# Attention outputs in two PSUM banks by turns, gates in other banks, weights split by halves, and new instruction orders

### What does this kernel compute?

```python
# x (64,128,128), ctx (64,77,128); per core 8 items of the 64
x = x + cross_attention(layernorm(x), ctx)     # 16 heads of width 8, softmax over 77 keys, biases
f = layernorm(x)
g = sigmoid(f @ gate_w.T)                      # 16 experts, the top 4 kept and normalised
hin, vin = f @ e_win, f @ e_vin                # 16 experts of width 64
routed = sum over experts of (silu(hin) * vin * combine) @ e_wout
shared = (silu(f @ ws_in) * (f @ vs_in)) @ ws_out   # width 128
x = x + routed + shared
```

### What does the change do?

Items 2, 4 and 6 put their attention outputs in `acc_ps`, the others stay in `pv_ps`; the reciprocal's buffer is doubled, and `attend` of an item waits for the residual of the item two before it (item 1 still waits for that of item 0, and item 2 for the values that were in its bank). The turned tokens and gates of group 0 move from `acc_ps` to `front`, its turned combination weights from `acc_ps` to a half of `score_ps`, and the waits of what uses those banks next follow. The splits of the three weight arrays, of 1,152 columns each, become six of 576. All four engines get another order; TensorE's has two more warm-up steps (19 for 17) and no other step added or removed.

```diff
--- before.py
+++ after.py
 PE_ORDER = """
 warm:0 warm:1 warm:2 warm:3 warm:4 warm:5 warm:6 warm:7 warm:8
-warm:9 turn_k:0 warm:10 warm:11 warm:12 project_k:0 project_k_direct:0 warm:13 turn_q:0
-warm:14 warm:15 warm:16 project_v:0 project_q_direct:0 project_q:0 project_v:1 turn_k:1 score:0
-project_k:1 project_v:2 score:1 project_v:3 turn_max:0 score:2 output_bias:0 shifted:0 shifted:1
-turn_q:1 score:3 shifted:2 turn_k:2 project_q:1 turn_max:1 attend:0 shifted:3 shifted:4
-project_v:4 shifted:5 project_k:2 project_out:0 attend:1 turn_q:2 project_v:5 score:4 project_q:2
-turn_k:3 score:5 project_out:1 project_v:6 turn_q:3 project_k:3 turn_max:2 score:6 project_q:3
-shifted:6 shifted:7 score:7 project_v:7 shifted:8 turn_max:3 score:8 attend:2 shifted:9
-shifted:10 score:9 shifted:11 project_out:2 score:10 turn_max:4 turn_ffn:0 attend:3 shifted:12
-shifted:13 score:11 shifted:14 project_out:3 score:12 turn_max:5 attend:4 shifted:15 shifted:16
-score:13 shifted:17 project_out:4 turn_max:6 score:14 attend:5 shifted:18 turn_ffn:1 score:15
-shifted:19 shifted:20 project_out:5 gate:0 turn_max:7 attend:6 shifted:21 shifted:22 hidden:0
-shifted:23 project_out:6 turn_comb:0 attend:7 hidden:1 project_out:7 down:0 turn_ffn:2 spread_comb:1
-hidden:2 turn_ffn:3 hidden:3 gate:1 spread_comb:2 hidden:4 down:1 spread_comb:3 hidden:5
-spread_comb:4 spread_comb:5 hidden:6 down:2 spread_comb:6 hidden:7 hidden:8 spread_comb:7 down:3
...
+warm:9 turn_k:0 warm:10 warm:11 warm:12 project_k:0 project_k_direct:0 warm:13 warm:14
+warm:15 warm:16 warm:17 project_v:0 project_v:1 turn_q:0 turn_k:1 warm:18 project_q:0
+project_q_direct:0 project_k:1 project_v:2 score:0 turn_q:1 project_q:1 score:1 project_v:3 output_bias:0
+score:2 turn_max:0 turn_k:2 shifted:0 shifted:1 project_v:4 score:3 shifted:2 project_k:2
+turn_max:1 attend:0 project_v:5 turn_q:2 shifted:3 shifted:4 project_q:2 score:4 turn_k:3
+project_out:0 shifted:5 score:5 project_v:6 attend:1 turn_q:3 project_k:3 turn_max:2 score:6
+project_q:3 shifted:6 shifted:7 score:7 project_v:7 shifted:8 project_out:1 score:8 turn_max:3
+attend:2 shifted:9 shifted:10 score:9 shifted:11 project_out:2 turn_max:4 score:10 attend:3
+shifted:12 shifted:13 score:11 turn_ffn:0 shifted:14 project_out:3 score:12 turn_max:5 attend:4
+shifted:15 shifted:16 score:13 shifted:17 project_out:4 score:14 turn_max:6 attend:5 shifted:18
+turn_ffn:1 shifted:19 score:15 shifted:20 project_out:5 gate:0 turn_max:7 attend:6 shifted:21
+shifted:22 hidden:0 shifted:23 project_out:6 turn_comb:0 attend:7 hidden:1 project_out:7 down:0
+turn_ffn:2 spread_comb:1 hidden:2 turn_ffn:3 hidden:3 gate:1 spread_comb:2 down:1 hidden:4
+spread_comb:3 hidden:5 spread_comb:4 spread_comb:5 hidden:6 down:2 spread_comb:6 hidden:7 down:3
+spread_comb:7 down:4 hidden:8 hidden:9 spread_comb:8 down:5 down:6 turn_comb:1 hidden:10
+spread_comb:9 hidden:11 spread_comb:10 down:7 spread_comb:11 down:8 hidden:12 hidden:13 spread_comb:12
...
 ACT_ORDER = """
-turned_k:0 high_k:0 high_k_direct:0 turned_q:0 high_q_direct:0 high_q:0 turned_k:1 high_k:1 maxima:0
-norm1:2 norm1:3 expo:0 expo:1 turned_q:1 expo:2 turned_k:2 maxima:1 high_q:1
-expo:3 expo:4 norm1:4 expo:5 high_k:2 norm1:5 norm1:6 norm1:7 turned_q:2
...
+turned_k:0 high_k:0 high_k_direct:0 turned_q:0 turned_k:1 high_q:0 high_q_direct:0 norm1:2 norm1:3
+high_k:1 turned_q:1 high_q:1 maxima:0 turned_k:2 expo:0 expo:1 expo:2 high_k:2
+maxima:1 norm1:4 norm1:5 turned_q:2 expo:3 expo:4 high_q:2 turned_k:3 expo:5
+norm1:6 norm1:7 turned_q:3 maxima:2 high_k:3 high_q:3 expo:6 expo:7 split_high:0
+expo:8 maxima:3 expo:9 expo:10 expo:11 maxima:4 norm2:0 norm2:1 split_high:1
+expo:12 expo:13 ffn_in:0 expo:14 maxima:5 split_high:2 split_high:3 split_high:4 expo:15
...
-        def misc(g):
-            return (acc_ps if g == 0 else pv_ps)[:, :]
+        def ffn_bank(g):
+            return (front if g == 0 else pv_ps)[:, :]
+
+        def comb_bank(g):
+            return score_ps[:, 0:512] if g == 0 else pv_ps[:, :]
+
+        def attend_bank(n):
+
+            return (acc_ps if n in (2, 4, 6) else pv_ps)[:, :]
...
-        rden, oT_s = sb("rden", [128, TOK]), sb("oT_s", [128, 2, TOK])
+        rden, oT_s = sb("rden", [128, 2, TOK]), sb("oT_s", [128, 2, TOK])
...
+        def half_cols(i):
+
+            return slice(HT * 64 * (i % 2), HT * 64 * (i % 2) + HT * 64)
...
             def split_low(i):
-                f, hi, lo = ((win_f, win_hi, win_lo), (vin_f, vin_hi, vin_lo), (wout_f, wout_hi, wout_lo))[i]
+                f, hi, lo = ((win_f, win_hi, win_lo), (vin_f, vin_hi, vin_lo), (wout_f, wout_hi, wout_lo))[i // 2]
+                c = half_cols(i)
                 pool.wait_ge(split_hi, i + 1)
-                pool.tensor_tensor(lo[:, :], f[:, :], hi[:, :].bitcast(F32), ALU.subtract).then_inc(split_ok, 1)
+                pool.tensor_tensor(lo[:, c], f[:, c], hi[:, c].bitcast(F32), ALU.subtract).then_inc(split_ok, 1)
...
             def split_high(i):
-                f, hi = ((win_f, win_hi), (vin_f, vin_hi), (wout_f, wout_hi))[i]
-                for half in (win_in, vin_in, wout_in)[i]:
-                    act.wait_ge(half, 16)
-                nc.scalar.copy(hi[:, :], f[:, :]).then_inc(split_hi, 1)
+                f, hi = ((win_f, win_hi), (vin_f, vin_hi), (wout_f, wout_hi))[i // 2]
+                c = half_cols(i)
+                act.wait_ge((win_in, vin_in, wout_in)[i // 2][i % 2], 16)
+                nc.scalar.copy(hi[:, c], f[:, c]).then_inc(split_hi, 1)
...
             def one_over(n):
                 dve.wait_ge(pv_mm, n + 1)
-                dve.reciprocal(rden[:, :], pv_ps[:, 128:256]).then_inc(rden_ok, 1)
+                if n >= 2:
+                    dve.wait_ge(on_ok, n - 1)
+                dve.reciprocal(rden[:, n % 2, :], attend_bank(n)[:, 128:256]).then_inc(rden_ok, 1)
 
             def normalise(n):
                 dve.wait_ge(rden_ok, n + 1)
                 if n >= 2:
                     dve.wait_ge(proj_mm, n - 1)
-                dve.tensor_tensor(oT_s[:, n % 2, :], pv_ps[:, 0:128], rden[:, :], ALU.mult).then_inc(on_ok, 1)
+                dve.tensor_tensor(oT_s[:, n % 2, :], attend_bank(n)[:, 0:128], rden[:, n % 2, :], ALU.mult).then_inc(on_ok, 1)
 
             def residual1(n):
                 dve.wait_ge(proj_mm, n + 1)
                 dve.wait_ge(xb_ok, n // GROUP + 1)
-                dve.tensor_tensor(x2[:, n, :], pv_ps[:, 256:384], x_s[:, n, :], ALU.add).then_inc(x2_ok, 1)
+                dve.tensor_tensor(x2[:, n, :], attend_bank(n)[:, 256:384], x_s[:, n, :], ALU.add).then_inc(x2_ok, 1)
...
                 if n == 0:
                     pe.wait_ge(bias_set, 1)
+                elif n == 1:
+                    pe.wait_ge(x2_ok, 1)
+                elif n == 2:
+                    pe.wait_ge(vz_ok, 7)
                 else:
-                    pe.wait_ge(x2_ok, n)
+                    pe.wait_ge(x2_ok, n - 1)
                 for part in range(2):
                     for i in range(3):
                         for u in range(QUART):
-                            last = pe.matmul(pv_ps[QD * u:QD * u + QD, 128 * part:128 * part + 128],
+                            last = pe.matmul(attend_bank(n)[QD * u:QD * u + QD, 128 * part:128 * part + 128],
                                              head_mask[:, i, :] if part else vz[:, n, i, u, :], pT[:, s, 2 * u + i if i < 2 else 8 + u, :], start=(i == 0), stop=(i == 2))
                 last.then_inc(pv_mm, 1)
 
             def project_out(n):
                 pe.wait_ge(on_ok, n + 1)
-                pe.matmul(pv_ps[:, 256:384], oT_s[:, n % 2, :], wo_s, start=True, stop=True).then_inc(proj_mm, 1)
+                pe.matmul(attend_bank(n)[:, 256:384], oT_s[:, n % 2, :], wo_s, start=True, stop=True).then_inc(proj_mm, 1)
 
...
                 g = j // 2
@@ -910,24 +929,26 @@
                 if g:
                     pe.wait_ge(x2_ok, NB)
                 else:
-                    pe.wait_ge(vz_ok, NB)
+                    pe.wait_ge(q_lo_ok, PAIRS)
                 if j % 2:
                     pe.wait_ge(f_hi_ok, j)
                 for i in range(2):
                     c = 2 * TOK * (j % 2) + TOK * i
-                    last = pe.transpose(misc(g)[:, c:c + TOK], xln2[:, 2 * j + i, :], ident_s[:, :])
+                    last = pe.transpose(ffn_bank(g)[:, c:c + TOK], xln2[:, 2 * j + i, :], ident_s[:, :])
...
             def turn_comb(g):
                 pe.wait_ge(parts_ok, 2 * g + 2)
+                if g == 0:
+                    pe.wait_ge(mx_ok, 2 * NB)
                 for i in range(GROUP):
-                    last = pe.transpose(misc(g)[0:2 * EXPERTS, TOK * i:TOK * i + TOK],
+                    last = pe.transpose(comb_bank(g)[0:2 * EXPERTS, TOK * i:TOK * i + TOK],
                                         comb_parts[:, GROUP * g + i].rearrange("p a e -> p (a e)").bitcast(F32), ident_s[:, :])
...
                 if p == 0:
                     pe.wait_ge(f_lo_ok, 2 * g + 2)
```

(67 more changed lines are left out.)

### Where does the old version spend its time?

The page is one execution under the profiler, slowest core; times in us unless marked ns, Lnnn a source line. Parts: engine busy times, 40 slices in busy tenths (PEclk is TensorE's granted clock), DMA queues, the critical chain, the costliest instruction groups (busy, mean ns, idle before and its releaser), DMA issues. The chain is left out here.

```text
span 109.1 us, 2616 instructions; the slowest of 8 cores (108.4 to 109.2 us)
## 1 busy us (share of the span) xinstructions
PE 100.0 (92%) x932; PEld 82.7 (76%) x932; DVE 78.4 (72%) x188; ACT 62.4 (57%) x123; POOL 60.4 (55%) x70
## 2 busy tenths in 40 slices
PE   6999599998899988999998979999989999999990
PEld 6999478787688867879877638778677888888870
DVE  5546998786998669697898852899991766979111
ACT  0434717976477688799586255965566283546020
POOL 5370742689999898795910477074748185404000
PEclk9999999999999999999999999999999999999999
DMA  2536028144187879000000000000000000030003
GB/s 63 108 80 119 6 73 190 51 121 87 33 173 194 195 170 293 18 0 6 0 0 6 0 3 0 0 0 0 0 6 0 0 0 0 0 96 0 0 0 96
DMA packets 7844, 5.96 MB, mean 55 GB/s; under 512 B 1073, under 2 KB 7065, under 8 KB 7833
## 3 DMA queue, kind: packets, MB, share of 16 engines
q1 hardware_dynamic: 7236, 5.47, 20.1%
q10 hardware_dynamic: 597, 0.35, 1.7%
HBM read 3.08 MB, written 0.52 MB: 33 GB/s over the span
## 5 line engine op out<-in xcount | busy, mean ns | idle before, releaser
L467 POOL TENSOR_TENSOR hid_lo<-hid,hid_hi 128x512 fp32r<-128x512 f32 x14 | 18.1, 1303 | 21.6 <-ACT hid_hi L592 21.6
L333 POOL TENSOR_TENSOR kz<-qk_in,mask_s 112x1232 fp32r<-112x1232 f32 x7 | 15.7, 2261 | 4.6 <-DMA qk_in<-qk_part 4.6
L539 ACT ACTIVATE pT<-exp_ps 128x512 f32<-128x512 f32 (+1 forms) x24 | 13.4, 593 | 3.9 <-PE exp_ps L884 3.9
L669 DVE TENSOR_REDUCE mx<-score_ps 128x8 f32<-128x616 f32 x16 | 12.8, 798 | 1.9 <-PE score_ps L863 1.3
L592 ACT CAST hid_hi<-hid 128x512 fp32r<-128x512 f32 x16 | 9.9, 620 | 6.6 <-DVE hid L750 4.1
L884 PE MATMUL exp_ps<-qk_in,kz 112*128 112x128 f32 (+1 forms) x96 | 12.4, 265 | 0.0
L884 PEld LDWEIGHTS exp_ps<-qk_in,kz 112*128 112x128 f32 (+1 forms) x96 | 10.4, 169 | 2.2 <-issue 1.2
L675 DVE RECIPROCAL rden<-pv_ps 128x128 f32<-128x128 f32 x8 | 7.6, 954 | 4.4 <-PE pv_ps L899 4.4
L863 PE MATMUL score_ps<-kz,qk_in 96*128 96x308 f32 x32 | 8.3, 340 | 2.6 <-DVE qk_in L635 1.5
L779 PE MATMUL score_ps<-warm_s 128*128 128x128 f32 x34 | 7.5, 396 | 1.0 <-POOL warm_s L409 1.0
L779 PEld LDWEIGHTS score_ps<-warm_s 128*128 128x128 f32 x34 | 6.8, 298 | 1.1 <-POOL warm_s L409 1.0
(11 more groups left out here) (177 smaller groups left out, 261.5 us busy)
## 6 DMA issues: line engine op xcount, KB each, us to landing
qk_in<-qk_part SPq DMA_DIRECT2D x9, 128.0 KB, 3.3
qk_in<-qk_part SPq DMA_DIRECT2D x9, 77.0 KB, 2.9
win_f<-in_win SPq DMA_DIRECT2D x2, 288.0 KB, 4.3
vin_f<-in_vin SPq DMA_DIRECT2D x2, 288.0 KB, 5.7
wout_f<-in_wout SPq DMA_DIRECT2D x2, 288.0 KB, 6.0
x_s<-in_x SPq DMA_DIRECT2D x2, 128.0 KB, 2.7
x_s<-in_x SPq DMA_DIRECT2D x1, 256.0 KB, 4.5
out<-win_f SPq DMA_DIRECT2D x1, 256.0 KB, 2.3
```

The source lines that it names most:

```text
L333: return eng.tensor_tensor(kz[:, n % 4, :, :].rearrange("p u (l k) -> p u l k", l=QUART), qk_in[:, j, :, 2 * TOK + KEYS * i:2 * TOK + KEYS ...
L467: pool.tensor_tensor(hid_lo[:, s, :], hid[:, s, :], hid_hi[:, s, :].bitcast(F32), ALU.subtract).then_inc(pool_lo_ok, 1)
L539: act.activation(pT[rows, n % 2, 4 * c:4 * c + 4, :], exp_bank(i)[rows, :].rearrange("p (t q) -> p t q", t=4), ACT.Exp, scale=SCALE).then_ ...
L669: dve.tensor_reduce(mx[:, n, 8 * h:8 * h + 8].rearrange("p (u l) -> p u l", u=2), score_ps.rearrange("p (u c) -> p u c", u=2)[:, :, 0:QUAR ...
```

### How fast was the old version?

| | |
|---|---|
| three timed runs | 111.0, 111.21, 112.67 us (median 111.21) |
| the profiled execution | 111.17 us, its span 109.2 us on the slowest core (108.4 to 109.2 over the cores) |
| TensorE matmul busy | 100.0 us, 92% of the span |
| VectorE | 78.4 us, 72% |
| ScalarE | 62.4 us, 57% |
| GpSimd | 60.4 us, 55% |

### What happened to the run time?

Run time went up by 0.75%.

The changed kernel took 112.35 us (median of 20 runs) against 111.05 us for the kernel before. The ratio is 1.0075, with a 95% interval of 1.0047 to 1.0103: slower by three quarters of a per cent.

What follows compares the result with a forecast made beforehand. TensorE was taken to bound the kernel, so only idle time could be won: 111.2 less 0.8, 0.3 and half of 0.5 gave about 109.9, with new short waits 110.1 us, range 108.5 to 111.5.

Steps and rivals of the forecast that it cites:

- Filling the wait for the first queries: TensorE's 1.44 us wait before the first score: key projection, third item's values and one warm-up go ahead, winning about 0.8 us.
- Two banks and the freer order: Attention outputs: a second bank wins about 0.3 us; placing `attend` freely may take 0.5 us more of small waits.
- The splits by halves: Weight splits, doubled in number: three more starts each on ScalarE and GpSimd, claimed to be off the path.
- The wait of 0.8 us for the one reused pair of banks: Feed-forward part: this wait of 0.8 us was claimed to stay, and the tail too.
- The way to the other side: Head: later query turn and direct projection delay the first score about 1 us, kept by busy VectorE; 112.0 us, no own chance.

### Why was the prediction wrong?

The prediction was 110.1 us, a gain of 1%; the kernel became 0.75% slower, at 112.35 us. Main cause: the new order brings TensorE's first score 1.8 us later, and two losses follow from it on some of the eight cores, while the time is that of the slowest. First, TensorE's clock falls more often: TensorE is busy for only 0.79 of the 2 us from 14 to 16 us, and on 61 of 156 cores, in 18 of 20 runs, the mean granted clock was below 0.99 (on those traced it fell to about half, 1.2 GHz, between 16 and 20 us); they ended at 109.8 us in the median, the others at 108.2. Second, two loads that the sync engine issues behind the queries went out 1.6 us later, and other cores waited for them.

The clock's part is shown by one pair of kernels on one chip: with the two loads issued earlier and nothing else mended the time was 112.47 us, 1.0117 of the kernel before (1.0078 to 1.0157); with TensorE's waits filled by idle products as well it was 111.22 us, 0.9982 (0.9942 to 1.0021), and none of 76 cores had a low clock, for 19 of 80. The loads' part is less firm. With the waits filled and the loads left late the time was 112.0 us, on another chip, and in its trace the five cores that waited 1.0 us or more at once for these loads or behind them ended at 108.8 to 110.0 us, the three others at 107.8 to 108.5. But the kernel before took 112.05 us on that chip too when its own wait was filled, with no late load to blame.

- *Filling the wait for the first queries wins 0.8 us.* This is the step of the prediction that failed: it won nothing. The wait is for a chain: the turn of the queries on TensorE, a copy on ScalarE, the direct projection, a rounding and its rest. The turn moved from 7.60 to 9.94 us (core 7), so the wait travelled with it, 1.45 us before and 1.38 us after, a second wait of 0.46 us came up behind it, and the first score started at 14.81 instead of 13.03 us. Work was put ahead of the wait, but the start of the chain had been put behind other work too: four more warm-ups and the values of the first two items. Both added warm-ups run ahead of the score, not one as the prediction has it.
- *Two banks and the freer order win 0.3 us and part of 0.5 us.* The direction was right. On one core without a fall or a late load TensorE's idle time between 30 and 60 us went from 2.0 to 0.8 us, the 0.47 us wait for the residual is gone from all eight traced cores, and the core made good the later start and ended at 108.0 instead of 108.9 us. Over all runs the cores at full clock ended 0.4 us earlier in the median (108.2 for 108.6), later start included. How that splits between banks and order was not tried.
- *The splits by halves are off the path.* Not on every core. With the halves in place, the waits filled and the loads early the kernel came out level with the one before, so the loss is not theirs. But the slowest traced core waited 1.8 us on ScalarE for a half of the first weights, and TensorE 1.5 us behind it; with early loads one core waited 1.5 us there, with both repairs one waited 1.0. The kernel before has a wait at that load too, of up to 0.8 us, so what of it is new stays open.
- *The wait of 0.8 us for the one reused pair of banks stays.* Right: 0.8 us in both.
- *The way to the other side: a first score later by about 1 us that stays to the end, 112.0 us.* The delay came, with 1.8 us, and the time is close, but not by that mechanism: a quiet core had won it all back by the end. What stayed was what the delay set off.
- *What was put at nothing: the fall of the clock on single cores.* The kernel before has it too, but on fewer cores (29 of 148), and these ended only 0.5 us later in the median, 109.1 for 108.6 us. The traces put the price itself closer together: from the first score to the first `attend` its two cores with a fallen clock took 7.62 us and the others 6.7, so 0.9 us; from the first score to the first shifted exponentials the changed kernel's took 5.7 to 5.8 us and the others 4.5 to 4.6, so 1.2 to 1.3. But the two were the cores that had begun the score earliest (12.66 and 12.93 us, the others from 13.03 on), and the changed kernel's three were its latest (15.14 to 15.32 us), so there the loss came on top of a late start. What made the fall twice as frequent is not taken apart: the wait is as long as before, but a second one follows it, and the whole stretch lies later. The profile before already had the sign of the fall, a mean clock of 0.984 on two cores and a granted clock of 0.83 between 10 and 20 us, right behind the one wait of 1.4 us.

The Trainium skill (TensorE: Matmul & The Clock Gate, What's actually happening) says that the clock gate is set by how busy TensorE has been recently. The runs agree: with the idle time of the head filled, cores with a low clock went from 61 of 156 to 3 of 80, and to none of 76 with the loads early.

### What carries over to other kernels?

Before crediting work that is moved ahead of a wait, follow the waited-for chain back to its first instruction and see whether that one was moved as well. When a start is moved, list what is issued in order behind it (loads on the same queue) and what the idle stretch around it does to TensorE's clock. On several cores, read every core's span and clock: a gain of 0.4 us on the median core is worth nothing when in nearly every run some core of the eight loses over 1 us.

### What did the runs show of the hardware?

- Behind a stretch in which TensorE was busy for 0.79 of 2 us the clock fell on some cores and not on others, with the same products at nearly the same times; it was a matter of frequency (39% of the cores), not of yes or no. In the kernel before, a core busy for 0.56 of 2 us kept its clock. With 1.50 of 2 us, and the loads early, no core of 76 was low.
- Which core it took went with the time of its first score since the start of its span. With the new order the clock fell on all six traced cores from 15.2 us on, two of four at 15.14 us and none of 14 before that; with the old order on the three earliest of 16 (12.66 to 12.93 us). The reason stays open.
- The fall cost 0.9 us in the kernel before and 1.2 to 1.3 us in the changed one, over the products right behind it. The medians of the cores' spans differ by 0.5 and 1.6 us, because the cores it took had started early in the one and late in the other; differences of spans are not its price.
- The last store is a source of scatter by itself. It ended 2.7 to 3.0 us after VectorE's last sum had started on 61 of 64 traced cores, and 3.3, 3.5 and 4.65 us after it on the three others; the last of these made a core the slowest of its run, at 110.7 us.
